# Conditioned mixture of experts on one core: x in four parts, first products in a new order, row numbers between the picks

**Profile.** One profiled execution on the slowest core, in us unless ns is written; L12 is line 12 of the kernel. 1 busy time (PEld: TensorE's weight loads), 2 busy tenths in 40 slices (PEclk: granted clock), 3 DMA queues, 4 the chain that ended last, 5 costly groups with the idle time before them and its releaser, 6 DMA issues.

```text
span 201.8 us, 3880 instructions
## 1 busy us (share of the span) xinstructions
PE 193.5 (96%) x1209; PEld 170.7 (85%) x1209; DVE 108.6 (54%) x308; ACT 82.5 (41%) x224; POOL 127.7 (63%) x116
## 2 busy tenths in 40 slices
PE   7699999799999999999999999999999999999992
PEld 6487998688898889899989888998898898989881
DVE  0568899783653744354435443453666344435483
ACT  2457484386943234323333332433234323433560
POOL 8300002739789599999999999998733366416700
PEclk9889999999999999999999999999999999999999
DMA  5999330599998203265456346104411211110915
GB/s 131 405 373 356 122 130 0 150 321 381 345 373 327 89 28 109 76 190 187 117 152 216 104 151 216 26 3 161 177 55 69 64 55 52 52 55 28 342 77 210
DMA packets 14403, 32.67 MB, mean 162 GB/s; under 512 B 2384, under 2 KB 7632, under 8 KB 14256
## 3 DMA queue, kind: packets, MB, share of 16 engines
q1 hardware_dynamic: 10704, 25.17, 36.1%
q0 software_dynamic: 2128, 5.64, 8.8%
q10 hardware_dynamic: 1552, 1.61, 2.5%
HBM read 25.45 MB, written 6.96 MB: 161 GB/s over the span
## 4 chain that ended last, share of the span: by engine, by line
PE 83%; DVE 8%; DMA 5%; ACT 1%; issue 1%; DVEq 0%; SPq 0%
PE gu L1169 27%; PE gu L1178 14%; PE ya L1206 8%; PE ht L1185 7%; PE ya L1207 7%; PE ya L1208 7%; DMA x<-x_t 3%; PE xt L1149 2%; DVE w_all L847 2%; PE gu L1223 2%; DMA rows<-cond_rows,src_i 2%; PE ya L1201 1%; PE ya L1200 1%; PE gu L1055 1%; PE gu L1236 1%
## 5 line engine op out<-in xcount | busy, mean ns | idle before, releaser
L1169 PE MATMUL gu<-w_all,xs_hi 128*128 (+2 forms) x276 | 70.7, 378 | 0.1
L872 DVE TENSOR_TENSOR hid<-gu,sg 128x256 f32<-128x256 f32 x46 | 19.5, 424 | 62.4 <-ACT sg L611 62.4
L1169 PEld LDWEIGHTS gu<-w_all,xs_hi 128*128 128x128 f32 x276 | 46.8, 189 | 4.4 <-issue 0.3
L611 ACT ACTIVATE sg<-gu 128x256 f32<-128x256 f32 x46 | 17.6, 383 | 72.3 <-PE gu L1178 72.3
L458 POOL TENSOR_TENSOR w_all<-raw,w_all 128x1024 fp32r<-128x1024 f32 (+2 forms) x14 | 43.9, 3149 | 3.6 <-DVE w_all L860 3.5
L452 POOL DMA_INDIRECT rows<-cond_rows,src_i x22 | 21.9, 994 | 31.6 <-DVE src_i L828 27.1
L1178 PE MATMUL gu<-w_all,xs_lo 128*128 (+1 forms) x138 | 40.6, 375 | 0.0
L1206 PE MATMUL ya<-w_all,h_hi 128*128 (+1 forms) x115 | 38.5, 335 | 0.5 <-DVE rows L893 0.3
L474 POOL DMA_INDIRECT expert_rows<-rows,dst_i x21 | 20.2, 963 | 23.1 <-DVE hid L872 12.2
L1207 PE MATMUL ya<-w_all,h_hi 128*128 (+1 forms) x115 | 32.5, 283 | 0.0
L1208 PE MATMUL ya<-w_all,h_lo 128*128 (+1 forms) x115 | 32.4, 281 | 0.0
(11 more groups left out here) (190 smaller groups left out, 264.5 us busy)
## 6 DMA issues: line engine op xcount, KB each, us to landing
raw<-expert_weights SPq DMA_DIRECT2D x6, 896.0 KB, 5.4
raw<-expert_weights SPq DMA_DIRECT2D x6, 640.0 KB, 5.4
raw<-expert_weights SPq DMA_DIRECT2D x6, 512.0 KB, 3.9
expert_rows<-zeros SPq DMA_DIRECT2D x1, 2048.0 KB, 17.1
rows<-expert_rows SPq DMA_DIRECT2D x4, 512.0 KB, 5.0
cond_rows<-c_rows ACTq DMA_DIRECT2D x4, 256.0 KB, 2.2
raw<-x_t SPq DMA_DIRECT2D x1, 1024.0 KB, 5.1
out_t<-raw SPq DMA_DIRECT2D x4, 256.0 KB, 2.2
```

The costliest lines, as they stand in the source:

```text
L872: nc.vector.tensor_tensor(hid[i % HBUFS][:, :].rearrange("p (a b) -> p a b", b=P), bank[:, :].rearrange("p (a k b) -> p a k b", k=2, b=P)[ ...
L1169: nc.tensor.matmul(out, stay_hi[:, kc * P:(kc + 1) * P], moving(at, part + first + kc * P, n), start=kc == 0 and part == HI_COLS, stop=False)
```

**Starting point.**

| | us |
|---|---|
| median of 3 executions | 203.43 (203.31 to 203.46) |
| the profiled execution's own time | 203.51 |
| span of the profiled execution | 201.8 |
| PE busy | 193.5 (96%) |
| DVE busy | 108.6 (54%) |
| ACT busy | 82.5 (41%) |
| POOL busy | 127.7 (63%) |

**Computes.**

```python
H = einsum('btd,od->bto', x, W)
delta = einsum('btr,bor->bto', einsum('btd,brd->btr', x, A[idx]), Bm[idx]) * s[idx]
c = H + delta                                  # 1024 x 256
li = round(c @ w_gate.T * 128)                 # 8 experts
shifted = clip(li - li.max(-1), -128, None)
w = EXP_LUT[shifted + 128]; w = w / w.sum(-1)
top_w, top_i = top_k(w, 2); top_w = top_w / top_w.sum(-1)
out = x + sum over e of combine[:, e] * (silu(c @ w1[e].T) * (c @ w3[e].T)) @ w2[e].T   # hidden 704
```

**Change tried.** All of the small weights (`pack`) and x now go on the queue of SyncE: the adapter part of the pack, x in four parts (token half by feature half), and the rest of the pack. Before, x came in three parts there, and the pack on ScalarE's queue. ScalarE copies x in four parts, then the rest of the pack, and its first weight copy stands behind the adapter copies. TensorE makes the second half's adapter product ahead of the transposes, adds a part of c for tiles 0 and 1 in the prologue, and finishes the logits of one half before the other. In the rank chain a clamp is fused with the sort key (keys are scaled by 1/8), the end positions of the experts come from a ninth row of a prefix sum, and the row number is a bit mask. On TensorE the product that gives the row numbers stands between the two feature halves of slot 0's picks; on VectorE `tokens_of_rows` stands ahead of the split of expert 0's third piece and of slot 0's low part.

```diff
 sync:
-            for kc in range(KC):
-                sp.dma_start(x[:, kc, 0:HALF], x_dram[:, kc, 0:HALF]).then_inc(x_in[kc], 16)
-            sp.dma_start(x[:, :, HALF:], x_dram[:, :, HALF:]).then_inc(x_in[2], 16)
+            sp.dma_start(pack[:, 0:PK_W], pack_dram[:, 0:PK_W]).then_inc(pack_a_in, 16)
+            for h in range(HALVES):
+                for kc in range(KC):
+                    sp.dma_start(x[:, kc, tok_of(h)], x_dram[:, kc, tok_of(h)]).then_inc(x_in[h][kc], 16)
+            sp.dma_start(pack[:, PK_W:], pack_dram[:, PK_W:]).then_inc(pack_in, 16)
 scalar:
-            act.dma_start(pack[:, 0:PK_W], pack_dram[:, 0:PK_W]).then_inc(pack_a_in, 16)
-            act.dma_start(pack[:, PK_W:], pack_dram[:, PK_W:]).then_inc(pack_in, 16)
...
-            act.wait_ge(x_in[2], 16)
-            copy(x_hi[:, :, HALF:], x[:, :, HALF:]).then_inc(x_hi_ready, 1)
+            for h in range(HALVES):
+                for kc in range(KC):
+                    act.wait_ge(x_in[h][kc], 16)
+                    copy(x_hi[:, kc, tok_of(h)], x[:, kc, tok_of(h)]).then_inc(x_hi_ready, 1)
+            act.wait_ge(pack_in, 16)
+            copy(pk_hi[:, PK_W:], pack[:, PK_W:PK_G]).then_inc(pk_hi_ready, 1)
...
-            expert_hi(0, 0)
             act.wait_ge(g_done, 1)
...
             copy(xa_hi[1][:, :], xa[1][:, :]).then_inc(xa_hi_ready, 1)
-            act.wait_ge(pack_in, 16)
-            copy(pk_hi[:, PK_W:], pack[:, PK_W:PK_G]).then_inc(pk_hi_ready, 1)
+            expert_hi(0, 0)
...
-            slot_hi(0)
+            first_hi(0)
+            expert_hi(1, 2)
+            first_hi(1)
 vector:
-            chain(nc.vector.tensor_scalar(full(z), full(z), LUT_MIN, -LUT_MIN / 2, ALU.max, ALU.add))
-            chain(nc.vector.scalar_tensor_tensor(full(key), full(z), float(EXPERTS), tie[:, :], ALU.mult, ALU.add))
+            chain(nc.vector.scalar_tensor_tensor(full(key), full(z), LUT_MIN, tie[:, :], ALU.max, ALU.add))
...
-            beside(nc.vector.scalar_tensor_tensor(ends[:, :], filled[:, :], 1.0, filled[:, :], ALU.max, ALU.max))
-            chain(nc.vector.scalar_tensor_tensor(ends[:, :], base_of[:, :], 1.0 / P, ends[:, :], ALU.mult, ALU.add))
-            beside(nc.vector.tensor_copy(ends_i[:, :], ends[:, :]))
...
-            chain(nc.vector.tensor_scalar(slot_f[:, :], slot_f[:, :], 1.0, float(EXPERTS), ALU.add, ALU.min))
-            chain(nc.vector.tensor_tensor(slot_w[:, :], slot_f[:, :], digits[:, :], ALU.mult))
+            chain(nc.vector.scalar_tensor_tensor(slot_w[:, :], slot_f[:, :], EXPERTS - 1.0, digits[:, :],
+                                                 ALU.min, ALU.mult))
...
-                chain(nc.vector.tensor_copy(code[:, :], ht[1][:, 0:SLOTS + 1]))
-                chain(nc.vector.tensor_scalar(second[:, :], code[:, :], TOKENS + 0.5, float(TOKENS),
-                                              ALU.is_gt, ALU.mult))
-                chain(nc.vector.scalar_tensor_tensor(token[:, :], code[:, :], 1.0, second[:, :],
-                                                     ALU.max, ALU.subtract))
-                nc.vector.tensor_scalar(src_i[:, :], token[:, :], 1.0, None, ALU.subtract).then_inc(src_ready, 1)
+                chain(nc.vector.tensor_scalar(token_i[:, :], ht[1][:, 0:SLOTS + 1], TOKENS - 1.0, None, ALU.add))
+                nc.vector.tensor_scalar(src_i[:, :], token_i[:, :], TOKENS - 1, None,
+                                        ALU.bitwise_and).then_inc(src_ready, 1)
...
             expert_lo(0, 1).then_inc(raw_free[1], 1)
+            tokens_of_rows()
             expert_lo(0, 2)
-            slot_lo(0)
-            tokens_of_rows()
+            first_slot_lo(0)
+            first_slot_lo(1)
 tensor:
             adapters_hi(0)
             adapters_lo(0)
+            adapters_hi(1)
             turn_small()
-            adapters_hi(1)
+            pe.wait_ge(pk_hi_ready, 2)
+            base_of_hi(0)
             router_of_x()
             adapters_lo(1)
             pe.wait_ge(g_lo_ready, 1)
             for h in range(HALVES):
                 logits_of_x(h)
-            for h in range(HALVES):
                 pe.wait_ge(xa_lo_ready, h + 1)
                 logits_of_xa(h).then_inc(logits_made, 1)
             turn_logits(0)
+            base_of_hi(1)
             turn_logits(1).then_inc(logits_done, 1)
...
             pe.wait_ge(picks_ready, 1)
+            first_rows(0)
             pe.wait_ge(hot_ready, 1)
             for j in range(CHOICES):
                 ... (row numbers)
+            first_rows(1)
```

More of the change, by code:

```diff
@@ L66 @@
 BITS = 4
+ONES_OF_WORD = sum(1 << (BITS * i) for i in range(PER_WORD))
 LATE_SLOTS = (1,)
@@ L89 @@
             0.0031588352285325527, 1.2130615711212158, 310.5437927246094, 39749.59375]
-KEY_OFFSET = 8.0 * (1 - LUT_MIN / 2)
+KEY_OFFSET = 1.0 - LUT_MIN
 ROUND_SIGNED = 1.5 * 2.0 ** 23
@@ L131, in moe_kernel @@
         tie = sb("tie", [P, TILES * EXPERTS])
-        lower = sb("lower", [P, EXPERTS, EXPERTS])
+        lower = sb("lower", [P, EXPERTS + 1, EXPERTS])
         row_no = sb("row_no", [P, P])
@@ L141, in moe_kernel @@
         filled = sb("filled", [P, EXPERTS])
-        based = sb("based", [P, EXPERTS, EXPERTS])
-        base_of = sb("base_of", [P, EXPERTS])
+        based = sb("based", [P, EXPERTS + 1, EXPERTS])
+        base_of = sb("base_of", [P, EXPERTS + 1])
         first_pos = sb("first_pos", [P, TILES])
-        ends = sb("ends", [P, EXPERTS])
         ends_i = sb("ends_i", [P, EXPERTS], I32)
@@ L161, in moe_kernel @@
         second = sb("second", [P, SLOTS + 1])
-        token = sb("token", [P, SLOTS + 1])
+        token_i = sb("token_i", [P, SLOTS + 1], U32)
         spare = sb("spare", [P, SLOTS + 1])
@@ L237, in moe_kernel @@
         xt = ps("xt")
-        x_in = [sem(f"x_in{i}") for i in range(3)]
+        x_in = [[sem(f"x_in{h}{kc}") for kc in range(KC)] for h in range(HALVES)]
         pack_a_in = sem("pack_a_in")
@@ L255, in moe_kernel @@
         turned = sem("turned")
-        turned_out = sem("turned_out")
+        w_turned_out = sem("w_turned_out")
+        b_turned_out = sem("b_turned_out")
         g_done = sem("g_done")
@@ L349, in turned_at, with halves_of @@
             return 2 if s + 1 in LATE_SLOTS else 1
+        first_at = [xt[:, 0:P], ya[:, 0:P]]
+        def halves_of(s):
+            return KC + s
         LOW_HALF = slice(0, TAIL)
@@ L390, in _ @@
             raw_weights(2)
-            sp.wait_ge(xt_done, 1)
+            sp.wait_ge(xt_done, halves_of(0))
             raw_weights(STAGED_LOW)
@@ L428, in _ @@
             nc.gpsimd.affine_select(out=lower[:, :, :], in_=lower[:, :, :], compare_op=ALU.is_gt, fill=0.0, base=0,
-                                    pattern=[[1, EXPERTS], [-1, EXPERTS]], channel_multiplier=0)
+                                    pattern=[[1, EXPERTS + 1], [-1, EXPERTS]], channel_multiplier=0)
             nc.gpsimd.memset(ones[:, :], 1.0)
@@ L432, in _ @@
                 nc.gpsimd.memset(tie[:, :].rearrange("p (t e) -> p t e", e=EXPERTS)[:, :, e:e + 1],
-                                 KEY_OFFSET + EXPERTS - 1 - e)
+                                 KEY_OFFSET + (EXPERTS - 1 - e) / EXPERTS)
             nc.gpsimd.iota(iota_r[:, :, :], [[1, P], [0, CHOICES]], base=0, channel_multiplier=0,
@@ L447, in _ @@
                                  float(1 << (BITS * i)))
-            nc.gpsimd.iota(slot_no[:, :, :], [[1, SLOTS + 1], [0, EXPERTS]], base=0, channel_multiplier=0,
+            nc.gpsimd.iota(slot_no[:, :, :], [[P, SLOTS + 1], [0, EXPERTS]], base=0, channel_multiplier=0,
                            allow_small_or_imprecise_dtypes=True).then_inc(consts_ready, 1)
@@ L572, in _ @@
             copy(pk_hi[:, 0:PK_W], pack[:, 0:PK_W]).then_inc(pk_hi_ready, 1)
-            for kc in range(KC):
-                act.wait_ge(x_in[kc], 16)
-                copy(x_hi[:, kc, 0:HALF], x[:, kc, 0:HALF]).then_inc(x_hi_ready, 1)
-            act.wait_ge(x_in[2], 16)
-            copy(x_hi[:, :, HALF:], x[:, :, HALF:]).then_inc(x_hi_ready, 1)
+            for h in range(HALVES):
[4 more added lines that the diff above has]
+            copy(pk_hi[:, PK_W:], pack[:, PK_W:PK_G]).then_inc(pk_hi_ready, 1)
             act.wait_ge(turned, 1)
-            copy(w_t[:, :, :, :].rearrange("p a b c -> p (a b c)"), xt[:, :]).then_inc(turned_out, 1)
-            act.wait_ge(turned, 2)
-            copy(b_t[:, :, :].rearrange("p a b -> p (a b)"), gu[3][:, 0:DIM]).then_inc(turned_out, 1)
+            copy(w_t[:, :, :, :].rearrange("p a b c -> p (a b c)"), xt[:, :]).then_inc(w_turned_out, 1)
             act.wait_ge(xa_masked, 1)
             copy(xa_hi[0][:, :], xa[0][:, :]).then_inc(xa_hi_ready, 1)
-            expert_hi(0, 0)
             act.wait_ge(g_done, 1)
@@ L602, in _ @@
             expert_hi(1, 1)
-            expert_hi(1, 2)
             def silu(i):
@@ L619, in slot_hi, with first_hi @@
             def slot_hi(s):
-                act.wait_ge(xt_done, s + 1)
```

(90 more changed lines are left out.)

**Effect.** The edit saved 0.95% of the run time.

The changed kernel takes 201.01 us (median of ten executions, 200.24 to 202.60) where the kernel before, measured beside it, takes 202.81 us (ten executions). The ratio is 0.9905, with a 95% interval of 0.9878 to 0.9933, so the gain is about 1.9 us, between 1.4 and 2.5. The profiled execution took 201.05 us (before: 203.51).

A forecast was written before the change was run, and what follows sets the result against it. The prediction took TensorE to bound the kernel from about 45 us, so prologue savings reach the end if weights keep up: 2 + 0.8 + 0.4 = 3.2 us, giving 200.2 us, range 198.8 to 201.9.

The forecast's parts named there:

- a way through which time reaches the end: From about 45 us on, waits are nearly all TensorE, product behind product; the end moves by what the prologue saves.
- The three terms: Prologue savings: loads and order 2 us, ranks 0.8 us, row numbers 0.4 us; sum 3.2 us.
- the range: Forecast time of the whole kernel: 198.8 to 201.9 us, likeliest 200.2 us.
- the earlier gather: Row numbers in the prologue: gather starts about 5 us earlier, no longer waited for; only 0.4 us counted.
- VectorE is full until 45 us: Row numbers: weight remainders are only moved on a full VectorE, so only two lost steps count, 0.4 us.
- Loads and order: Prologue up to the logits: x first on one queue, adapter product before transposes, logits by halves; together about 2 us.
- a router 1.5 to 2 us earlier: Router's start in the prologue: x ahead on one queue and second adapter product before transposes save 1.5 to 2 us.
- finishing one half's logits first: Logits in the prologue: hides about half of the two copies' 1.10 us; first weight copy and remainder take some back.
- the risk that the prediction named for the other side: Prologue: small weights land late and hold the router, or earlier gathers collide with weight loads; 204.2 us, slower chance 0.07.
- The rank chain: Ranks on VectorE: one clamp of 0.20 us leaves the way, fused slot-word steps save about 0.6; together 0.8 us.

**Why the prediction was right in direction and too large in size.**

The prediction was 200.2 us, a gain of 3.2 on 203.4, and named a way through which time reaches the end: TensorE is packed from some 45 us on, so what the prologue saves comes out at the end. The kernel takes 201.0 us, a gain of 1.9 (1.4 to 2.5) on 202.8, the median of ten executions of the kernel before. The way was right: from slot 1's first product to the end of the span it takes 162.9 us before and 162.9 after, and 162.4 to 163.4 in the other profiles. The three terms were mis-sized, one too small and two too large, so that the time falls into the range partly by luck.

**The main cause of the gain is the earlier gather, which the prediction put at 0.4 us and which brings 0.9.** With the row numbers alone moved ahead, the kernel takes 0.9954 of before (0.9933 to 0.9975), about half of the whole gain. Counted from the start of the rank chain, the gather starts 2.2 us earlier there (13.2 us after it instead of 15.4), but only the wait that it ends can come through: TensorE stood 0.98 us before slot 1's transposes, waiting for the fetched rows, and now doesn't wait there. The prediction saw that wait go and then gave nothing for it, since "VectorE is full until 45 us" and the weight remainders are only moved. That step failed. In the trace before, VectorE too stood idle 0.92 us behind the same rows:

```profile
37.39 0.44 PE L1149 MATMUL xt<-ident,rows 128*128 128x128 f32 x2 [0.98 <-DMA rows<-cond_rows,src_i]
...
38.28 0.42 DVE L864 TENSOR_TENSOR xs_lo<-xt,xs_hi 128x256 fp32r<-128x256 f32 x1 [0.92 <-ACT xs_hi L553]
```

A slice that is 0.7 to 0.9 busy is not full. Both engines hung on one transfer, so ending it early freed both: from slot 0's to slot 1's first product it takes 6.0 us with the row numbers moved, against 6.7. The 0.9 us is that of the whole edit, the two steps fewer for the row number included.

**Loads and order were put at 2 us, and are worth far less.** The forecast of a router 1.5 to 2 us earlier came true in the pair of profiles (12.31 to 10.67 us), but by luck, for a reason that was read past. In the profiled execution of before TensorE's granted clock was 0.50 from 8.9 to 12 us, and the second adapter product and the transposes, which the sum counted as work that stood in the way, ran at half speed. The clock row of that execution's page shows it, in tenths by slices of 5 us:

```profile
PEclk9889999999999999999999999999999999999999
```

Three kernels with the same old prologue, profiled at whole clock, start the router at 10.96, 11.13 and 11.18 us. From the copy of x's second half to the router it took 3.15 us at half clock (9.16 to 12.31) and 2.15 to 2.17 at whole clock, so 1.0 us of the 1.64 is the clock of that execution. What the new order saves at whole clock is 0.4 us, where the small weights land by about 8.9 us; in one profile, of the prologue alone, they landed at about 10.0 us and the router was later than with the old prologue, at 11.61. This is the risk that the prediction named for the other side. On top, finishing one half's logits first was to hide 0.55 us of two copies and hid nothing: before, the second copy already started 0.06 us after the last logits product (17.28 to 17.34). Instead, the early part of c between the last transposes holds the chain for 0.3 us (6.46 us from router to rank chain, against 6.12 with the old order and 6.17 with the transposes first). The prologue put alone on the kernel before gives 0.9984 (0.9957 to 1.0011); taken out of the changed kernel it leaves 0.9935 (0.9909 to 0.9961), so it is worth some 0.3 to 0.6 us, which no single comparison settles. Part of that is the clock again: the mean granted clock was below 0.995 in 21 of 80 executions with the old prologue and in 3 of 38 with the new one, and the kernel before takes 203.32 us (median of 14) where it was below and 202.63 (of 33) where it wasn't. Among executions at or above 0.995 alone, the new prologue is worth 0.2 us put alone (202.63 to 202.40) and 0.3 us in the whole (201.31 to 201.01), and the whole change 1.6. Where in the span the clock fell is on record for the profiled executions alone, so that the new prologue prevents it isn't shown.

The Trainium skill's page "TensorE: Matmul & The Clock Gate", section "What's actually happening", says that the clock has two settings, 1.2 and 2.4 GHz, and depends on how busy the engine was of late. The trace agrees as to the levels: 0.50 and 1.00 here, and 0.43 against 0.23 to 0.24 us from one adapter product to the next.

**The rank chain was put at 0.8 us, and is worth 0.2 to 0.4 beside the other parts.** Only the clamp lies on the way to the product of the ranks, and it counts there only because parts of c were moved ahead, so that TensorE now waits 0.7 us for the picks instead of being at work: 2.96 us from rank chain to that product with the old chain, 2.88 with the new chain and the old order, 2.72 with both. The steps behind the picks (0.6 us on VectorE) pass beside TensorE's products of c and of slot 0's picks, which set when slot 0 starts: from rank chain to slot 0's first product it is 13.57 us with the old chain in the changed kernel and 13.34 with the new one, no more than the clamp's share. With the old rank chain put back the changed kernel takes 0.9923 of before (0.9894 to 0.9953), 0.4 us more than with the new one by the medians, with overlapping intervals. Put alone on the kernel before, the shorter chain measured 1.0031 (1.0004 to 1.0057), and why is open.

**The sum.** The single parts (0.9, 0.3 and a loss of 0.6 us) don't add up to 1.9 us; taken out of the whole, the prologue and the rank chain are worth about 0.6 and 0.4 us, and with the row numbers' 0.9 that makes 1.9. That the parts help each other is argued and not shown: nearly half of the gap is the shorter rank chain's loss of 0.6 us, whose cause is open, and no run takes the row numbers out of the whole. One way of it is seen: TensorE, freed by the early parts of c, is there when the clamp's time is saved. In the profiled executions the whole change starts slot 1 only 0.27 us ahead of the kernel with the row numbers alone (36.39 against 36.66), so most of the 1.0 us between their times isn't in these traces. The pair of profiles shows a lead of 3.2 us at the last scatter and 2.5 at the end: from there to the last addition it took 14.47 us before (183.49 to 197.96) and 15.18 after (180.32 to 195.50). In the chain of waits of the changed kernel (start, length, what) the last scatter and the rows read back stand there, where the kernel before has TensorE's products:

```profile
180.32 2.41 DMA expert_rows<-rows,dst_i
...
184.07 7.08 DMA rows<-expert_rows
```

In the other kernels this stretch took 14.5 to 14.9 us; what sets it wasn't tried.

**What to carry to other kernels.**

Before a term is read from a stretch of the trace, look at the granted clock of that stretch, and at more than one execution: a step that runs at half clock in the one profiled execution looks like work in the way. A load that is moved early is worth the wait that it ends, no more, but all of it, if the other engine that seems full was idle behind the same load: look for the idle time of each engine at that point and not at its busy share in a slice. An order that puts the early copies of one tensor ahead moves another tensor to the end of the queue; count when the last of them lands.

**What the runs showed of the hardware that was not expected.**

TensorE fell to half clock in the profiled execution of before between 8.0 and 8.9 us, after it had stood idle 0.88 and 0.71 us in front of two adapter products, and came back at about 12 us. In the execution with the old prologue put back it stood idle longer (2.2 us in all, 1.4 at a time) and the stretch from 8 to 12 us shows 1.00; what decides isn't shown here. A mean clock as low as in that execution isn't rare: in 14 of 47 executions of the kernel before the mean granted clock of the whole span was below 0.995 (0.992 in the profiled one), and their median time is 0.7 us longer than that of the others.

With the small weights and x on one queue, the copy of the last of them could start at 8.7 to 8.9 us in three profiles and at 10.0 in one; with two queues that of the last part of x started at 8.8 to 9.2. The Trainium skill's page "DMA: Bandwidth & Descriptors", section "Issuing engines are not separate DMA queues", says that transfers of all issuing engines share the same 16 DMA engines and interleave. The traces agree in that the 16 engines are full either way: their mean busy share from 8.0 to 8.9 us is 1.08 with two queues (kernel before) and 1.02 with one (changed kernel). In the changed kernel the small weights, last in the order, land last.
